# A graph layer's gathered rows: three 256-column products into one sum in place of a 512- and a 256-column product into two halves

## The edit

Each gathered tile is summed by three products of 256 columns, one for each part, all into columns 0 to 255 of the bank. Before, one product of 512 columns put parts 0 and 1 into the two halves of the bank and one of 256 columns added part 2 to the first half. The one-hot matrix is so named by three products for a tile and no longer by two. VectorE then adds one half and not two, so one of its two additions per block and the semaphore between them go. The product with zeros that closes each block's sum, and the one that closes a phase, have 256 columns in place of 512.

```diff
-        half_sum = sem("half_sum")
...
                 own_term = root_sb[:, bass.ds(b * D, D)] if not isinstance(b, int) else root_sb[:, b * D:(b + 1) * D]
-                dve.tensor_tensor(own_term, agg_ps[:, 0:D], own_term, ALU.add).then_inc(half_sum, 1)
-                dve.wait_ge(half_sum, (phase - 1) * BLOCKS + b + 1)
-                return dve.tensor_tensor(to[:, :], agg_ps[:, D:2 * D], own_term, ALU.add)
+                return dve.tensor_tensor(to[:, :], agg_ps[:, 0:D], own_term, ALU.add)
...
                 for u in range(GROUP):
-                    pe.matmul(agg_ps[:, :], hots(u), rows(u * ROW, 2 * D), start=(opens and u == 0), stop=False)
-                    last = pe.matmul(agg_ps[:, 0:D], hots(u), rows(u * ROW + 2 * D, D), start=False, stop=False)
+                    for part in range(PARTS):
+                        last = pe.matmul(agg_ps[:, 0:D], hots(u), rows(u * ROW + part * D, D),
+                                         start=(opens and u == 0 and part == 0), stop=False)
                 return last
...
-                pe.matmul(agg_ps[:, :], zeros[:, 0:P], zeros[:, :], start=False, stop=True).then_inc(agg_done, 1)
+                pe.matmul(agg_ps[:, 0:D], zeros[:, 0:P], zeros[:, 0:D], start=False, stop=True).then_inc(agg_done, 1)
...
-                pe.matmul(agg_ps[:, :], zeros[:, 0:P], zeros[:, :], start=True, stop=True) \
+                pe.matmul(agg_ps[:, 0:D], zeros[:, 0:P], zeros[:, 0:D], start=True, stop=True) \
                     .then_inc(tile_free, TILES_P - GROUP * (GROUPS - 1))
```

## The computation

```python
def _rgcn_layer(x, W, root, bias, src, dst, seg):
    agg = jax.ops.segment_sum(x[src], seg, num_segments=N_REL * N_NODES)
    agg = agg.reshape(N_REL, N_NODES, -1)
    return jnp.einsum('rnd,rde->ne', agg, W) + x @ root + bias
...
x = x + _L0_gnn_ref(_layernorm(x, axis=-1), weights, roots, biases, edge_index, edge_type_8)   # relu, relu, sigmoid
x = x + _L0_ffn_ref(_layernorm(x, axis=-1)[None], router_w, w1, b1, w2, b2)[0]                  # 8 experts, top 2
```

## The kernel as it stood

| what | value |
|---|---|
| time, median of 3 runs | 6611.26 us (6601.61 to 6618.75) |
| span of the profiled execution | 6608.9 us |
| TensorE matmul busy | 4769.2 us (72%), 18807 instructions |
| TensorE weight loads busy (overlap the matmuls) | 2586.8 us (39%) |
| VectorE busy | 1720.0 us (26%) |
| ScalarE busy | 1304.9 us (20%) |
| GpSimd busy | 4835.1 us (73%), 4900 instructions |
| mean granted TensorE clock | 0.793 of full speed |
| DMA | 1395.61 MB, mean 211 GB/s |

### Its profile

One profiled execution on the slowest core, in us unless ns is written; L12 is line 12 of the kernel. 1 busy time (PEld: TensorE's weight loads), 2 busy tenths in 40 slices (PEclk: granted clock), 3 DMA queues, 4 the chain that ended last, 5 costly groups with the idle time before them and its releaser, 6 DMA issues.

```text
span 6608.9 us, 86981 instructions
## 1 busy us (share of the span) xinstructions
PE 4769.2 (72%) x18807; PEld 2586.8 (39%) x18808; DVE 1720.0 (26%) x3676; ACT 1304.9 (20%) x2649; POOL 4835.1 (73%) x4900
## 2 busy tenths in 40 slices
PE   6886767766667666666666667676777777777787
PEld 3442333333333332333333333332555555555555
DVE  7993111111111111111111111111222222222222
ACT  3441111111111111111111111111222222223223
POOL 4667777777777776777777777776777777777774
PEclk9997777777777776777777677776899999999998
DMA  6677777777777776777777777776666666666664
GB/s 240 266 269 235 219 223 220 219 218 221 220 219 221 217 218 203 220 220 219 221 218 219 219 221 219 219 224 199 185 188 188 188 188 188 190 189 190 190 190 124
DMA packets 507365, 1395.61 MB, mean 211 GB/s; under 512 B 119235, under 2 KB 155423, under 8 KB 507343
## 3 DMA queue, kind: packets, MB, share of 16 engines
q0 software_dynamic: 300192, 922.27, 47.5%
q1 hardware_dynamic: 164887, 306.15, 13.7%
q10 hardware_dynamic: 42264, 166.96, 7.0%
HBM read 1102.81 MB, written 289.78 MB: 211 GB/s over the span
## 4 chain that ended last, share of the span: by engine, by line
POOL 24%; issue 15%; PE 15%; DMA 6%; POOLq 1%; ACT 0%; DVE 0%; ACTq 0%; DVEq 0%; SPq 0%
POOL gathered L511 24%; DMA gathered<-table,stage_idx 6%; PE agg_ps L1069 4%; PE y_ps L1133 3%; PE y_ps L1143 3%; PE agg_ps L1070 2%; PE y_ps L1046 1%; POOLq L499 0%; PE root_ps L1158 0%; PE root_ps L1124 0%; PE tr_ps L1009 0%; PE agg_ps L1119 0%; POOLq L509 0%; ACT hT L650 0%; DMA table<-rows_out 0%
## 5 line engine op out<-in xcount | busy, mean ns | idle before, releaser
L511 POOL DMA_INDIRECT gathered<-table,stage_idx x4689 | 4495.8, 959 | 1503.4 <-issue 1358.9
L1069 PE MATMUL agg_ps<-gathered,hot_ring 128*128 (+1 forms) x4689 | 2112.4, 475 | 1604.3 <-POOLq L493 1468.5
L1070 PE MATMUL agg_ps<-gathered,hot_ring 128*128 (+1 forms) x4689 | 1552.6, 331 | 0.0
L1069 PEld LDWEIGHTS agg_ps<-gathered,hot_ring 128*128 (+1 forms) x4689 | 525.2, 112 | 2597.7 <-issue 2336.2
L1046 PE MATMUL y_ps<-gnn_w_sb,hT 128*128 128x512 f32 x1968 | 1060.2, 700 | 59.8 <-ACT hT L540 59.8
L845 DVE TENSOR_TENSOR root_sb<-agg_ps,root_sb 128x256 f32 (+1 forms) x147 | 62.4, 424 | 3306.1 <-PE tr_ps L1009 2688.9
L1046 PEld LDWEIGHTS y_ps<-gnn_w_sb,hT 128*128 128x128 f32 x1968 | 435.8, 228 | 624.7 <-issue 610.8
L540 ACT ACTIVATE hT<-tr_ps 128x256 f32<-128x256 f32 x98 | 37.5, 383 | 2918.3 <-PE tr_ps L1009 2914.8
L1070 PEld LDWEIGHTS agg_ps<-gathered,hot_ring 128*128 (+1 forms) x4689 | 526.0, 112 | 202.2
L467 POOL TENSOR_TENSOR rows_out<-residual,rows_out 128x512 bf16<-128x512 f32 x196 | 334.7, 1709 | 193.6 <-ACT rows_out L597 193.6
L1133 PEld LDWEIGHTS y_ps<-hT,w_sb 128*128 128x128 f32 x3136 | 452.9, 212 | 21.6
(11 more groups left out here) (135 smaller groups left out, 2455.0 us busy)
## 6 DMA issues: line engine op xcount, KB each, us to landing
table<-rows_out ACTq DMA_DIRECT2D x196, 768.0 KB, 3.8
hot_ring<-onehots SPq DMA_DIRECT2D x522, 288.0 KB, 3.7
table<-rows_out SPq DMA_DIRECT2D x98, 768.0 KB, 3.7
gathered<-table,stage_idx POOLq DMA_INDIRECT x4689, 3.1
onehots<-hots SPq DMA_DIRECT2D x174, 288.0 KB, 2.1
gnn_w_sb<-in_L_gnn_weights_dram SPq DMA_DIRECT2D x6, 1024.0 KB, 8.1
x_sb<-in_x_dram ACTq DMA_DIRECT2D x48, 128.0 KB
out_dram<-out_sb ACTq DMA_DIRECT2D x48, 128.0 KB
```

The costliest lines, as they stand in the source:

```text
L511: pool.indirect_dma_start(out=gathered[:, n * ROW:(n + 1) * ROW], out_offset=None, in_=rows_of, in_offset=bass.IndirectOffsetOnAxis(ap=sta ...
L1069: pe.matmul(agg_ps[:, :], hots(u), rows(u * ROW, 2 * D), start=(opens and u == 0), stop=False)
L1070: last = pe.matmul(agg_ps[:, 0:D], hots(u), rows(u * ROW + 2 * D, D), start=False, stop=False)
```

## On the chip

New time over old: 0.9986, so close to no change.

The changed kernel takes 6599.86 us (median of 20 runs, 6595.38 to 6603.63) against 6608.78 us of the kernel before in the same comparison. The ratio is 0.9986 (95% interval 0.9980 to 0.9993): 9 us faster, with 4.6 to 13 us in the interval. The profiled execution has a span of 6597.1 us, 11.8 us under the span before.

The account below looks back on a forecast made before the run. GpSimd's issue of gathers was taken to bound the kernel, 5999 us of 6609. The sum was 6611 less 2 to 3 us, from layer changes and the end, giving 6608 us, range 6593 to 6625.

Parts of the forecast that it names:

- The sum of 2 to 3 us: Whole kernel: the expected gain, 6611 less 2 to 3 us, with 2 us from layer changes and end.
- GpSimd's issue of gathers: Where the change acts: 4689 gathers, busy and idle before them, take 5999 us of the 6609, 1.28 us each.
- the addition and half of the zero product: Summing a layer's last block: about 0.7 us saved at each of two layer changes and the end, 2 us in all.
- the other additions lost on VectorE: VectorE's block sums: 147 additions of 0.42 us go in all, on an engine that mostly waits.
- a third product costs some 0.1 us a tile: TensorE's tile sums: if the third weight load doesn't hide, some 0.1 us longer a tile, 0.3 us a group.
- the ring of gathered tiles: Between GpSimd and TensorE: takes up 0.3 us a group in a pace of 3.8 us that GpSimd sets.
- the shorter sum saves 0.7 us: Last block's sum of a layer: about 0.7 us at each of two layer changes and at the end, 2 us in all.
- The slower rival: Phase 3: third product costs 0.2 us a tile, 300 us, a sixth reaching gathers: about 6660 us; chance of slower 0.08.

Follow-up runs that it names:

- the one on another chip: Kernel before with one input of the shared one-hot's comparison in phases 1 and 2 read from PSUM, not SBUF: 6600.50 us against 6620.77 there, ratio 0.9968.

## Review

### Why the prediction was right, and where its sum was not

**The outcome.** The prediction said 6608 us within 6593 to 6625, with a chance of 0.86 that the time would count as the same. The time is 6599.86 us, 0.14% below the kernel before: inside the range and in the likeliest class. The sum of 2 to 3 us that led there was made of the wrong terms, though. That the time fell inside is in part luck: a gain of 14.3 us that the sum didn't hold and a cost of 3.2 us that it put at nothing partly cancel, and the range is 32 us wide.

**That GpSimd's issue of gathers, one indirect DMA for each tile of 128 edges, is the bound: right.** The 4689 gathers fill 5990 us of the span before and 5976 after, at 1.25 us each where nothing disturbs them. TensorE's 5,121 more products, 144.5 us more of busy time, and as many more weight loads left the idle time before gathers at 1503 us.

**That the addition and half of the zero product count only where a layer's last block is summed, and that the other additions lost on VectorE are worth nothing, since this engine mostly waits: this step failed, and it held the main cause of the gain.** As work they were worth nothing, but they set the moment at which the next VectorE operation ran. That operation is the comparison that makes, once for each block, the one-hot matrix of the tiles that two blocks share. It has both inputs in SBUF, and a gather that starts while it runs is held up (1.12 us in place of 0.95 in the case at 2110 us).

The zero product that closes a block's sum starts at nearly the same moment of the gathers' 1.25 us cycle in both kernels, in the median 0.32 us after a gather's start before and 0.34 after. Before, the comparison followed 2.18 us later, so 2.50 us or two cycles after that gather's start, which is just where another one starts: 37 of 97 comparisons stood at 1.12 to 1.25 us of the cycle, and the next gather, due at 1.25, started under them. After, it follows 1.51 us later: one addition fewer takes away 0.46 us, and the zero product of half the width 0.21. Now 2 of 97 stand there, and 41 at 0.50 to 0.62 us, where the comparison mostly ends before the next gather. The lengthening of gathers in phases 1 and 2 (what they take beyond the median of 0.946 us each) fell from 54.9 to 40.6 us, 14.3 us, more than the whole 11.8 us between the two spans. Of these, 10.6 us are this comparison's. The rest is mostly that of the subtractions that make the third part of a table row, which also have two SBUF inputs.

That this shift and not the three products for a tile made the gain is shown in two ways. Leaving out one addition in the old kernel, with the old products, gave 6593.75 us against 6609.45 and cut the comparison's part from 11.3 to 4.2 us; by the traces' times the shorter zero product gives the step from there to 0.7, though no run changed it alone. Adding an idle addition ahead of the comparison in the changed kernel brought it back to 6609.51 us, against 6609.45 of the old one. That it works by the second SBUF input is shown by reading one input of the comparison from PSUM, with all else as before: the ratio was 0.9968, and the comparison's part fell from 11.3 us to 0.0. A fourth run is weaker: with the idle addition in the old kernel, the comparison's part fell to 3.3 us, but the ratio of 0.9994 (0.9985 to 1.0003) shows no difference in time. The gains with one addition left out and with the input in PSUM, 15.7 and 20 us, are larger than the comparison's part explains, and what made up the rest stays open.

The Trainium skill states the rule behind this in "SBUF — State Buffer", section "Who interferes with whom": a VectorE instruction with two SBUF inputs contends with a GpSimd instruction that reads SBUF, and one with at most one SBUF input, outside the modes that use two ports, does not. The traces agree for these gathers, which take their row numbers from SBUF: 1.12 us under the comparison with both inputs in SBUF, 0.95 under the same comparison with one in PSUM. The same section says that a probe did not show `tensor_tensor`, the instruction of this comparison, stalling a DMA; for these indirect gathers the measurement is otherwise.

**That a third product costs some 0.1 us a tile if its weight load is not hidden, and that the ring of gathered tiles takes this up: the price was right, the ring's part not everywhere.** The third product costs 3.2 us over the 27 tiles of the last block's sum, 0.12 us a tile. While gathers are still to come, this disappears behind GpSimd. Behind the last gather there is no gather to wait for, TensorE alone sets the pace, and the 3.2 us go to the end: that sum's 12.9 us became 16.2, and with phase 3 put back to two products it was 12.7 again.

**That the shorter sum saves 0.7 us at each of two layer changes and at the end: seen in the last sum, not in the time.** Behind the start of the last zero product the last addition starts 0.3 us later and not 0.9. From that addition to the end, though, the runs take from 26.3 to 28.0 us, and GpSimd's waits at the two layer changes, 56.7 us before and 57.4 after, range from 26.5 to 30.5 us for single ones, so that savings of this size can't be seen.

**The sum as the profiles have it:** gathers 14.3 us shorter, other parts of their stream 0.2, the start 0.6, and the end 3.3 us longer: 11.8 us between the two profiled executions, and 9 us between the medians. With one addition gone and the old products kept the gain was 15.7 us, against 9 for the whole change; the intervals of the two (0.9967 to 0.9985 and 0.9980 to 0.9993) overlap a little, so that the price of TensorE's part is shown by the last sum's 3.2 us and not by the medians.

**The slower rival, 6660 us if a third product costs 0.2 us a tile in phase 3 and a sixth of it reaches the gathers through a full ring:** it did not come. The third product cost 0.12 us a tile in the last sum, and all gathers' waits for TensorE stayed at 35 us (36.2 before, 34.7 after), so the ring took it up while gathers were to come.

### What to carry to other kernels

Where GpSimd issues indirect gathers without a pause, look at the spread of their durations and not only at the gaps: those above the median are held up by somebody, and the timeline shows by whom. There a VectorE operation with two SBUF inputs costs more than its own time, and reading one of the two from PSUM, or moving it to another place in the gather's cycle, takes that cost away, as both did for the comparison here. The larger part is still there: the subtractions that make the third part of a row lengthen gathers by 41.8 us in the changed kernel, and no run here aimed at them. A cost on TensorE that a slower producer hides still has to be counted once, for the work that is left when the producer has ended.

### What the runs showed of the hardware

- A gather is held up only by what is under way as it starts. In the kernel before, 241 gathers of phases 1 and 2 started with 0.15 us or more left of a VectorE operation with two SBUF inputs; 221 of them took longer by that time less 0.13 us, within 0.02 (0.30 us left at 2110.10 us, 0.17 us longer). With less than 0.1 us left, or where the operation started after the gather, none took 0.02 us longer.
- The other 20 started within 0.04 us of the operation's own start. There the gather took its normal time, and the operation took 0.03 to 0.07 us more (a comparison 0.59 to 0.62 us in place of 0.55).
- The same idle addition took the changed kernel's ratio to the kernel before from 0.9986 to 1.0004, and the kernel before's only to 0.9994: what an operation costs lay in where it put the one behind it (in the comparison's part, 0.7 to 8.6 us in the one and 11.3 to 3.3 in the other).
- The median gather took 946 ns in six of the profiled executions and 949 ns in the one on another chip, where the kernel before also took 6620.8 in place of 6609 us: compare within a chip.
